# Row maxima of the first layer's attention over all 128 rows, from a zero-filled copy of each head's query

## The chip, the cores and the metric

One core of a Trainium2 chip runs the whole program as one launch. The metric is device time in microseconds (us); a kernel is run several times and the median stands for it.

## The reference, cut to what matters

Four layers, each an attention-like part and a feed-forward part on `x` of shape (4, 1024, 128), with a layer norm before each. The change lies in the attention part of the first layer:

```
q, k, v = split_heads(xn @ Wq.T), split_heads(xn @ Wk.T), split_heads(xn @ Wv.T)   # 16 heads of 64
sim  = einsum('bhid,bhjd->bhij', q, k) * 64**-0.5
e    = exp(sim - max(sim, axis=-1))
attn = e / (sum(e, axis=-1) + 1e-10)
out  = einsum('bhij,bhjd->bhid', attn, v) @ Wo.T + bo
```

For each batch, head and query the row maximum of 1024 scores has to be known before the exponentials.

## The kernel before

All of the first layer's attention is in `wide_attention`. Two heads make a group; a unit is one group of one batch, so there are 4 x 8 = 32 units, each with 16 events (`EV`), 512 in all. Numbers are carried as a high and a low f16 part.

In one event TensorE does, in program order (the loop at the end of `block.tensor`):

- `scores(e)` (L316, L317): 8 matmuls, for 256 queries and 256 keys of both heads, keys on the partitions. They read stacks `qa`, `ka`, `qb`, `kb` that SyncE builds by 12 DMAs per unit from `nat_high` and `nat_low`. The stack carries the row maximum as extra rows of `qb`, so that it is subtracted inside the matmul.
- `maximum(n, m)` (L328), 13 events ahead of the scores: for 128 queries and 512 keys, queries on the partitions, one matmul for each head into its bank of `top`. Head 0 has its 64 rows of `nat_high["q"]` and `nat_high["k"]` on partitions 0 to 63, head 1 on 64 to 127; each matmul contracts over its own 64 rows. `top` has one buffer (two banks), so each call waits on `max_done`, counted by VectorE's reduce of the call before.
- at most one side job (L344 to L365): a projection of 512 columns of q or k (`k0`, `k1`, `q0`, `q1`) or of v (`v0`, `v1`), a transpose of the merged maxima (`shift`), a transpose of the finished rows (`turn`, L362) or the output projection (`out`, L365). They share one bank, `side`, and each waits until the job before has been read. Which event has which job is fixed in `timeline()`.
- `values(e - 3)` (L383 to L387): 24 matmuls of the probabilities with v.

VectorE goes through the same events: the reduce of `top` (L501), the merge of part maxima (L506), the reading of the side job (L444 and L446 split q, k and v in a high and a low part; L465 writes the maxima into `qb`; L474 adds to the result), and once in four events the normalisation (L483 to L487). ScalarE computes the exponentials twice (L414 whole, L417 as high f16), GpSimd the low part (L527). All order is by semaphores written by hand; each engine's queue is in program order.

SyncE loads the eight weight groups one by one (L279), then, for each unit, waits until `q1` has been read and until the scores of the unit two before are done, and issues the 12 stack DMAs (L292 to L297). Before the events VectorE fills `row_max` and the ones in `kb` (L491, L492), splits the first batch's input (L432, `split(0)`), and TensorE waits for that.

Of the kernel before, what the change touches and what calls it, by code (L numbers as in the profile page):

```python
# [7 lines left out]
F16 = mybir.dt.float16  # L8
# [5 lines left out]
P = 128  # L14
B, N = 4, 1024
T = B * N
BANK = 512
# [152 lines left out]
def wide_attention(nc, stage, res_t, xn_t, w_d, w_out_d, ident_d, consts_d, scale, eps):  # L170

    GROUPS, DH = 8, 64
# [4 lines left out]
    EV = 16  # L177
# [29 lines left out]
    def max_at(e):  # L207

        m = e + 13
        return (m // EV, m % EV) if 0 <= m < ALL else None  # L210

    with ExitStack() as ctx:
        pl = Place(nc, ctx, stage)
# [8 lines left out]
        nat_high = {c: pl.sb(f"nat_high_{c}", [P, 2, N], F16) for c in "qk"}  # L222
# [6 lines left out]
        prob_whole = pl.sb("prob_whole", [P, RING, 2, 2, QQ])  # L229
        prob_high = pl.sb("prob_high", [P, RING, 2, 2, QQ], F16)  # L230
        prob_low = pl.sb("prob_low", [P, RING, 2, 2, QQ], F16)
        part_max = pl.sb("part_max", [P, 2, 2, 2, 4])
        row_max = pl.sb("row_max", [P, 2, 2, P])
        rec = pl.sb("rec", [P, 2, 4])
# [3 lines left out]
        top = pl.ps("top", [P, 2, BANK])  # L238
# [5 lines left out]
        filled = pl.sem("filled")  # L244
        x_high_done = pl.sem("x_high_done")
        x_split = pl.sem("x_split")
        w_high_done = pl.sem("w_high_done")
        w_split = pl.sem("w_split")
        stack_in = [pl.sem(f"stack_in{r}") for r in range(2)]
        side_full = pl.sem("side_full")  # L250
        act_freed = pl.sem("act_freed")
# [2 lines left out]
        max_full = pl.sem("max_full")  # L254
# [11 lines left out]
        def wait_read(eng, job):  # L266
            if job in by_act:
                eng.wait_ge(act_freed, by_act[job] + 1)
            else:
                eng.wait_ge(dve_freed, by_dve[job] + 1)  # L270

        def wait_stack(eng, n):
            eng.wait_ge(stack_in[n % 2], STACK * (n // 2 + 1))

        with nc.Block() as block:
            @block.sync
            def _(eng):
                for g in range(GROUPS):
                    eng.dma_start(w[:, g, :], w_d[g, :, :]).then_inc(w_in, 16)  # L279
                    if g == 0:  # L280
                        eng.dma_start(ident[:, :], ident_d).then_inc(const_in, 16)
                        eng.dma_start(rowmask[:, :], consts_d).then_inc(const_in, 16)
                        eng.dma_start(wo[:, :, :], w_out_d).then_inc(const_in, 16)
                    eng.wait_ge(w_in, 16 * (g + 1))
                for n in range(units):
                    r = n % 2
                    wait_read(eng, ("q1", n))
                    if n >= 2:
                        eng.wait_ge(score_full, EV * (n - 1))
                    for h in range(2):  # L290
                        own = slice(DH * h, DH * h + DH)
                        eng.dma_start(qa[0:64, r, h, :], nat_high["q"][own, r, :]).then_inc(stack_in[r], 16)  # L292
                        eng.dma_start(ka[0:64, r, h, :], nat_high["k"][own, r, :]).then_inc(stack_in[r], 16)
                        eng.dma_start(qa[64:128, r, h, :], nat_low["q"][own, r, :]).then_inc(stack_in[r], 16)
                        eng.dma_start(ka[64:128, r, h, :], nat_high["k"][own, r, :]).then_inc(stack_in[r], 16)
                        eng.dma_start(qb[0:64, r, h, :], nat_high["q"][own, r, :]).then_inc(stack_in[r], 16)
                        eng.dma_start(kb[0:64, r, h, :], nat_low["k"][own, r, :]).then_inc(stack_in[r], 16)  # L297

            @block.tensor
            def _(eng):  # L300
                eng.wait_ge(const_in, CONSTS)
                eng.wait_ge(filled, 3)

                def scores(e):
                    n, r, quarter, pair = e // EV, e // EV % 2, e % EV // 4, e % 4
# [14 lines left out]
                def maximum(n, m):  # L320
                    r, qt, c = n % 2, m // 2, m % 2
                    if m == 0:
                        wait_read(eng, ("q1", n))
                    if EV * n + m:
                        eng.wait_ge(max_done, EV * n + m)
                    for h in range(2):
                        own = slice(DH * h, DH * h + DH)
                        mm = eng.matmul(top[:, h, :], nat_high["q"][own, r, qt * P:(qt + 1) * P],  # L328
                                        nat_high["k"][own, r, c * BANK:(c + 1) * BANK], start=True, stop=True)
                    mm.then_inc(max_full, 1)  # L330

                def side_job(job):
# [58 lines left out]
                for e in range(FIRST, END):  # L391
                    if 0 <= e < ALL:
                        scores(e)
                    if max_at(e):
                        maximum(*max_at(e))
                    for job in side_at.get(e, []):
                        side_job(job)
                    if LAG <= e < ALL + LAG:
                        values(e - LAG)
# [28 lines left out]
            def _(eng):  # L428
                def split(b):
                    at = slice(b * N, (b + 1) * N)  # L430
                    eng.wait_ge(x_high_done, b + 1)
                    eng.tensor_tensor(x_low[:, at], xn_t[:, at], x_high[:, at], ALU.subtract).then_inc(x_split, 1)  # L432
# [8 lines left out]
                def halves(high, low, src):  # L441

                    parts[0] += 1
                    eng.tensor_copy(high, src).then_inc(part_done, 1)  # L444
                    eng.wait_ge(part_done, parts[0])
                    return eng.tensor_tensor(low, src, high, ALU.subtract)  # L446

                def side_job(job):
                    what, n = job
                    b, r, i = n // GROUPS, n % 2, int(what[-1])  # L450
                    eng.wait_ge(side_full, nth[job] + 1)
                    at = slice(i * BANK, (i + 1) * BANK)
                    if what[0] in "qk":
                        if what == "k0" and n >= 2:
                            wait_stack(eng, n - 2)
                            eng.wait_ge(max_full, EV * (n - 1))
                        op = halves(nat_high[what[0]][:, r, at], nat_low[what[0]][:, r, at], side[:, :])
                    elif what[0] == "v":
                        if n >= 2 and i == 0:
                            eng.wait_ge(pv_done, EV * (n - 1))  # L460
                        dst = v[:, r, 4 * i:4 * i + 4, :, :]
                        op = halves(dst[:, :, :, 0:DH], dst[:, :, :, V1 + 1:VW], side.rearrange("p (a b c) -> p a b c", a=4, b=2))
                    elif what[:5] == "shift":
                        for h in range(2):
                            op = eng.scalar_tensor_tensor(  # L465
                                out=qb[64:128, r, h, at].rearrange("p (a b) -> p a b", a=4),
                                in0=side[64:128, h * P:(h + 1) * P].unsqueeze(1).broadcast_to([64, 4, P]), scalar=-1.0,
                                in1=rowmask[64:128, 4 * i:4 * i + 4].unsqueeze(2).broadcast_to([64, 4, P]),
                                op0=ALU.mult, op1=ALU.mult)
                    else:  # L470
                        cols = slice(b * N + i * BANK, b * N + (i + 1) * BANK)
                        if n:
                            wait_read(eng, (what, n - 1))
                        op = eng.tensor_tensor(res_t[:, cols], res_t[:, cols], side[:, :], ALU.add)  # L474
                    op.then_inc(dve_freed, 1)
# [14 lines left out]

                eng.memset(row_max[:, :, :, :], 0.0).then_inc(filled, 1)  # L491
                eng.memset(kb[64:128, :, :, :], 1.0).then_inc(filled, 1)  # L492
                split(0)
                eng.wait_ge(filled, 3)
                eng.wait_ge(const_in, CONSTS)
                for e in range(FIRST, END):
                    if max_at(e):
                        n, m = max_at(e)
                        qt, c, i = m // 2, m % 2, m // 8
# [1672 lines left out]
def program(nc, d, out):  # L2172

    gates = nc.dram_tensor("gates", (SMALL_EXPERTS + 2, T), F32, kind="Internal").ap()
    with ExitStack() as ctx:
# [11 lines left out]

        layer_norm(nc, "n0", res_t, xn_t, d["avg"], d["ident"], d["bias0"])
        wide_attention(nc, "a0", res_t, xn_t, d["w_qkv0"], d["w_o0"], d["ident"], d["rowmask0"], scale=64 ** -0.5, eps=1e-10)
        with nc.sbuf_tensor("xp_t", [P, T], F32) as xp_t:  # L2190
            whole_attention(nc, "b0", res_t, xn_t, xp_t, d["w_b0"], d["bias_b0"], d["ident"])
# [122 lines left out]
```

## Time and profile before

| | |
|---|---|
| median of 3 runs | 5488.65 us (5488.7, 5464.0, 5488.65) |
| the profiled execution | 5467.94 us, its span 5466.1 us |
| mean granted TensorE clock over the span | 0.935 of 2.4 GHz |
| busy over the span | TensorE 85%, VectorE 68%, ScalarE 59%, GpSimd 35% |
| the stage of the change | about 45 to 1420 us of the span |

In the rows below times are microseconds from the start of the span. A line of the profile names the engine (PE is TensorE's matmuls, PEld its weight loads, DVE VectorE, POOL GpSimd, ACT ScalarE, SPq SyncE's queue), the line of the kernel, the operation, the tiles written and read, and the shape. `64*128` or `128*128` ahead of a matmul's shape is the part of the array that it uses, rows by columns. Matmuls are pipelined: their starts say how they follow each other, their ends are modelled. A merged row carries a count, as x2.

### The profile page before, as it was taken

Reading aid. Unit: us, or ns where it says so; the run is one execution under the profiler, and the core shown is the slowest. Engines: PE = TensorE matmul, PEld = TensorE weight load, DVE = VectorE, ACT = ScalarE, POOL = GpSimd, SP = SyncE. Lnnn points to the kernel's source line nnn. Section 1 sums busy time; section 2 is a strip of 40 time slices with the busy share of each in tenths; the row PEclk is TensorE's granted clock in tenths of the full one; section 3 lists DMA queues with packets and bytes.
Section 4 is the critical chain, followed back from the end, with each engine's and each line's share of the span. In section 5 each row is a group of like instructions: output and inputs, shape, how many; then the busy total and the mean of one; then the engine's idle time right before and its main releaser. Section 6 shows DMA issues by size and latency. Waiting matters only on the chain. (4 is left out here: it accounts for less than half of the span.)

```text
span 5466.1 us, 91488 instructions
## 1 busy us (share of the span) xinstructions
PE 4642.9 (85%) x35498; PEld 2460.2 (45%) x35498; DVE 3722.6 (68%) x4525; ACT 3199.9 (59%) x4303; POOL 1918.1 (35%) x994
## 2 busy tenths in 40 slices
PE   6999999999888996888877998888699776658888
PEld 3666666666664441121213444776444322223333
DVE  6888888888446766888984775444477544467777
ACT  3777777777536763767774775444277422235554
POOL 3888888888402221000001231000022210036666
PEclk7999999999998997999997999999799878679999
DMA  2211121111001101000001110111111000045554
GB/s 56 47 38 37 37 48 37 37 41 44 4 1 67 69 20 41 23 25 28 12 9 54 64 58 14 52 52 52 51 46 61 31 8 4 1 109 124 124 124 98
DMA packets 85638, 252.25 MB, mean 46 GB/s; under 512 B 18052, under 2 KB 30500, under 8 KB 73188
## 3 DMA queue, kind: packets, MB, share of 16 engines
q1 hardware_dynamic: 85311, 247.65, 16.4%
q8 instruction: 234, 3.83, 0.3%
q14 instruction: 93, 0.76, 0.0%
HBM read 166.42 MB, written 11.98 MB: 33 GB/s over the span
## 5 line engine op out<-in xcount | busy, mean ns | idle before, releaser
L527 POOL TENSOR_TENSOR a_prob_low<-a_prob_whole,a_prob_high 128x1024 f16<-128x1024 f32 x512 | 1085.2, 2131 | 276.7 <-ACT a_prob_high L417 275.8
L2149 DVE TENSOR_TENSOR e_low<-e_whole,e_high 128x1024 f16<-128x1024 f32 x400 | 696.0, 1761 | 287.8 <-ACT e_high L2107 287.6
L501 DVE TENSOR_REDUCE a_part_max<-a_top 128x2 f32<-128x1024 f32 x512 | 626.3, 1223 | 218.4 <-PE a_top L328 212.5
L414 ACT ACTIVATE a_prob_whole<-a_score 128x1024 f32<-128x1024 f32 x512 | 525.6, 1027 | 332.6 <-PE a_score L317 320.6
L775 ACT ACTIVATE a_prob<-a_score 128x512 f32<-128x512 f32 x1024 | 533.0, 603 | 254.5 <-PE a_score L719 254.4
L806 DVE TENSOR_REDUCE a_part_max<-a_side 128x2 f32<-128x1024 f32 x512 | 595.1, 1220 | 83.9 <-PE a_side L690 83.9
L2104 ACT ACTIVATE e_whole<-e_hidden,e_bias 128x1024 f32<-128x1024 f32 x400 | 445.7, 1114 | 219.2 <-PE e_hidden L2055 127.0
L2132 POOL TENSOR_TENSOR all_res_t<-all_res_t,e_gated 128x1024 f32<-128x1024 f32 x100 | 238.9, 2389 | 819.6 <-DVE e_gated L2158 819.6
L417 ACT ACTIVATE a_prob_high<-a_score 128x1024 f16<-128x1024 f32 x512 | 522.0, 1019 | 0.0
L316 PE MATMUL a_score<-a_qa,a_ka 128*128 128x256 f16 x2048 | 476.2, 273 | 0.0
L317 PE MATMUL a_score<-a_qb,a_kb 128*128 128x256 f16 x2048 | 476.1, 273 | 0.0
L1912 POOL TENSOR_TENSOR e_scaled<-e_acted,e_gate 128x512 f32<-128x512 f32 x264 | 381.1, 1457 | 193.7 <-DVE e_acted L1930 167.4
L2107 ACT ACTIVATE e_high<-e_hidden,e_bias 128x1024 f16<-128x1024 f32 x400 | 443.2, 1108 | 0.0
L383 PE MATMUL a_o_ps<-a_v,a_prob_high 128*128 128x65 f16 x4096 | 428.2, 193 | 6.3 <-POOL a_prob_low L527 3.4
L385 PE MATMUL a_o_ps<-a_v,a_prob_high 128*128 128x64 f16 x4096 | 427.0, 194 | 0.0
L387 PE MATMUL a_o_ps<-a_v,a_prob_low 128*128 128x65 f16 x4096 | 424.6, 192 | 0.0
L2117 POOL TENSOR_TENSOR e_w_low<-e_w,e_w_high 128x1024 f16<-128x1024 f32 x25 | 74.9, 2997 | 969.5 <-ACT e_w_high L2083 969.5
L383 PEld LDWEIGHTS a_o_ps<-a_v,a_prob_high 128*128 128x128 f16 x4096 | 376.1, 96 | 85.8 <-DVE a_tokens L487 35.4
L385 PEld LDWEIGHTS a_o_ps<-a_v,a_prob_high 128*128 128x128 f16 x4096 | 377.8, 97 | 26.9 <-issue 10.9
L387 PEld LDWEIGHTS a_o_ps<-a_v,a_prob_low 128*128 128x128 f16 x4096 | 378.0, 98 | 0.0
L1934 DVE TENSOR_TENSOR e_low<-e_scaled,e_high 128x512 f16<-128x512 f32 x264 | 252.6, 957 | 140.4 <-ACT e_high L1887 140.4
L2053 PE MATMUL e_out<-e_high,e_w_high 128*128 128x512 f16 x800 | 304.7, 381 | 46.1 <-DVE e_low L2149 46.1
(312 smaller groups left out, 10097.9 us busy)
## 6 DMA issues: line engine op xcount, KB each, us to landing
e_gate<-gates SPq DMA_DIRECT2D x132, 512.0 KB, 9.9
e_gate<-gates SPq DMA_DIRECT2D x25, 2048.0 KB, 7.2
a_ka<-a_nat_high_k SPq DMA_DIRECT2D x128, 128.0 KB, 2.4
a_xb<-all_xn_t SPq DMA_DIRECT2D x32, 512.0 KB, 3.3
e_w<-in_w_moe SPq DMA_DIRECT2D x25, 512.0 KB, 7.7
a_qa<-a_nat_high_q SPq DMA_DIRECT2D x64, 128.0 KB, 2.4
a_qa<-a_nat_low_q SPq DMA_DIRECT2D x64, 128.0 KB, 2.4
a_qb<-a_nat_high_q SPq DMA_DIRECT2D x64, 128.0 KB, 2.4
```

What stands on the lines that cost most here:

```text
L316: eng.matmul(score[:, e % 2, h, i, :], ka[:, r, h, keys], qa[:, r, h, qs], start=True, stop=False)
L317: mm = eng.matmul(score[:, e % 2, h, i, :], kb[:, r, h, keys], qb[:, r, h, qs], start=False, stop=True)
L383: eng.matmul(o_ps[:, at:at + V1], high, v[:, r, kt, h, 0:V1], start=(pair == 0 and i == 0 and h == 0 and t == 0), stop=False, skip_group_c ...
L385: eng.matmul(o_ps[:, at:at + DH], high, v[:, r, kt, h, V1 + 1:VW], start=False, stop=False, skip_group_check=True)
L387: mm = eng.matmul(o_ps[:, at:at + V1], low, v[:, r, kt, h, 0:V1], start=False, stop=last, skip_group_check=True)
L414: eng.activation(prob_whole[:, e % RING, :, :, :], score[:, e % 2, :, :, :], ACT.Exp, scale=scale)
L417: eng.activation(prob_high[:, e % RING, :, :, :], score[:, e % 2, :, :, :], ACT.Exp, scale=scale).then_inc(exp_done, 1)
L501: eng.tensor_reduce(part_max[:, i, c, :, qt % 4], top[:, :, :], AX.X, ALU.max).then_inc(max_done, 1)
L527: eng.tensor_tensor(prob_low[:, e % RING, :, :, :], prob_whole[:, e % RING, :, :, :], prob_high[:, e % RING, :, :, :], ALU.subtract).then_ ...
L775: eng.activation(prob[:, e % RING, h, :], score[:, step % SLOTS, :], ACT.Exp).then_inc(exp_done, 1)
L806: op = eng.tensor_reduce(part_max[:, qt // 4, c, 2 * pair:2 * pair + 2, 24 + qt], side, AX.X, ALU.max)
L2149: eng.tensor_tensor(low[:, s % HR, :], whole[:, s % 2, :], high[:, s % HR, :], ALU.subtract).then_inc(low_done, 1)
```

## The change

A new f16 buffer `lone` has, for each of the two unit buffers and each head, 128 partitions by 1024 columns. It is filled with zeros once by VectorE, before `split(0)`. For each unit SyncE copies each head's 64 rows of high q into that head's own plane by one DMA, as soon as `q1` has been read and the maxima of the unit two before are done, and ahead of its wait for the scores. `maximum` then takes all 128 rows of `lone` and of `nat_high["k"]`; the other head's rows of k meet zeros. Its first call of a unit waits for the two DMAs in place of the read of `q1`. VectorE waits for them too before it overwrites the buffer two units later, and `filled` counts four.

```diff
+        lone = pl.sb("lone", [P, 2, 2, N], F16)
...
+        lone_in = [pl.sem(f"lone_in{r}") for r in range(2)]
...
                 for n in range(units):
                     r = n % 2
                     wait_read(eng, ("q1", n))
+                    if n == 0:
+                        eng.wait_ge(filled, 4)
+                    if n >= 2:
+                        eng.wait_ge(max_full, EV * (n - 1))
+                    for h in range(2):
+                        own = slice(DH * h, DH * h + DH)
+                        eng.dma_start(lone[own, r, h, :], nat_high["q"][own, r, :]).then_inc(lone_in[r], 16)
                     if n >= 2:
                         eng.wait_ge(score_full, EV * (n - 1))
...
-                eng.wait_ge(filled, 3)
+                eng.wait_ge(filled, 4)
...
                     if m == 0:
-                        wait_read(eng, ("q1", n))
+                        eng.wait_ge(lone_in[r], 32 * (n // 2 + 1))
                     if EV * n + m:
                         eng.wait_ge(max_done, EV * n + m)
                     for h in range(2):
-                        own = slice(DH * h, DH * h + DH)
-                        mm = eng.matmul(top[:, h, :], nat_high["q"][own, r, qt * P:(qt + 1) * P],
-                                        nat_high["k"][own, r, c * BANK:(c + 1) * BANK], start=True, stop=True)
+                        mm = eng.matmul(top[:, h, :], lone[:, r, h, qt * P:(qt + 1) * P],
+                                        nat_high["k"][:, r, c * BANK:(c + 1) * BANK], start=True, stop=True)
                     mm.then_inc(max_full, 1)
...
                             wait_stack(eng, n - 2)
+                            eng.wait_ge(lone_in[r], 32 * (n // 2))
                             eng.wait_ge(max_full, EV * (n - 1))
...
                 eng.memset(kb[64:128, :, :, :], 1.0).then_inc(filled, 1)
+                eng.memset(lone[:, :, :, :], 0.0).then_inc(filled, 1)
                 split(0)
-                eng.wait_ge(filled, 3)
+                eng.wait_ge(filled, 4)
```

## Rows read from the trace of the kernel before

**Rows 1.** Windows: busy us of each engine, granted clock (PEclk), DMA share, GB/s.
```profile
50.00:103.00 53.00, 26.35 (x94) 8.51 (x94) 37.35 (x42) 9.71 (x13) 6.38 (x7) 0.50 0.35 86
100.00:1390.00 1290.00, 1247.53 (x18354) 895.31 (x18353) 1058.13 (x1475) 989.34 (x1051) 1048.28 (x495) 1.00 0.17 39
```

**Rows 2.** Waits, 100 to 1390 us: waiter, releaser, total us, times, longest us.
```profile
DVE a_part_max L501 <- PE a_top L328: 206.9, 250, 1.5
PEld a_top L328 <- issue: 104.4, 493, 0.6
```

**Rows 3.** Timeline, event without side job: start, us, instruction, [idle before, its releaser].
```profile
939.26 0.27 PE L317 MATMUL a_score<-a_qb,a_kb 128*128 128x256 f16 x1
...
939.47 0.39 PE L328 MATMUL a_top<-a_nat_high_k,a_nat_high_q 64*128 64x512 f16 x2
...
939.79 0.20 PE L383 MATMUL a_o_ps<-a_v,a_prob_high 128*128 128x65 f16 x1
...
939.90 1.23 DVE L501 TENSOR_REDUCE a_part_max<-a_top 128x2 f32<-128x1024 f32 x1 [0.80 <-PE a_top L328]
...
941.50 0.39 PE L328 MATMUL a_top<-a_nat_high_k,a_nat_high_q 64*128 64x512 f16 x2
```

**Rows 4.** Timeline of TensorE behind the last maxima of the stage.
```profile
1401.23 0.27 PE L317 MATMUL a_score<-a_qb,a_kb 128*128 128x256 f16 x1
1401.34 0.38 PE L358 MATMUL a_side<-a_ident,a_row_max 128*128 128x128 f32 x2
```

**Rows 5.** Timeline of TensorE: a projection of three full-array matmuls, and what follows.
```profile
958.48 0.39 PE L344 MATMUL a_side<-a_x_high,a_w_high 128*128 128x512 f16 x1
...
959.14 0.19 PE L383 MATMUL a_o_ps<-a_v,a_prob_high 128*128 128x65 f16 x1
```

**Rows 6.** Timeline of one unit: four reduces that idled, and who waits behind them.
```profile
950.18 1.23 DVE L501 TENSOR_REDUCE a_part_max<-a_top 128x2 f32<-128x1024 f32 x1 [1.42 <-PE a_top L328]
...
952.78 0.30 PEld L365 LDWEIGHTS a_side<-a_mixed,a_wo 128*128 128x128 f32 x2 [0.24 <-DVE a_v L446]
...
955.87 1.23 DVE L501 TENSOR_REDUCE a_part_max<-a_top 128x2 f32<-128x1024 f32 x1 [0.68 <-PE a_top L328]
...
958.47 0.10 PEld L344 LDWEIGHTS a_side<-a_x_high,a_w_high 128*128 128x128 f16 x1 [0.26 <-DVE a_nat_low_k L446]
...
961.27 1.23 DVE L501 TENSOR_REDUCE a_part_max<-a_top 128x2 f32<-128x1024 f32 x1 [0.17 <-PE a_top L328]
...
964.08 0.39 PE L344 MATMUL a_side<-a_x_high,a_w_high 128*128 128x512 f16 x1 [0.18 <-DVE a_nat_low_q L446]
...
969.90 1.23 DVE L501 TENSOR_REDUCE a_part_max<-a_top 128x2 f32<-128x1024 f32 x1 [1.54 <-PE a_top L328]
...
972.51 1.13 PE L365 MATMUL a_side<-a_mixed,a_wo 128*128 128x512 f32 x2 [0.36 <-DVE a_qb L465]
...
991.97 1.23 DVE L501 TENSOR_REDUCE a_part_max<-a_top 128x2 f32<-128x1024 f32 x1 [1.43 <-PE a_top L328]
```

**Rows 7.** Timeline of the run-up, before the body of the stage.
```profile
47.43 3.47 DVE L492 MEMSET a_kb<- 64x4096 f16 x1 [0.91 <-issue]
...
64.39 0.60 PE L328 MATMUL a_top<-a_nat_high_k,a_nat_high_q 64*128 64x512 f16 x2 [1.51 <-DVE a_nat_low_q L446]
...
66.53 0.60 SPq L294 DMA_DIRECT2D a_qa<-a_nat_low_q  x1
66.81 3.50 DVE L432 TENSOR_TENSOR a_x_low<-all_xn_t,a_x_high 128x1024 f16<-128x1024 f32 x3 [2.47 <-ACT a_x_high L408]
...
70.22 1.22 DVE L501 TENSOR_REDUCE a_part_max<-a_top 128x2 f32<-128x1024 f32 x1
...
73.95 0.61 PE L328 MATMUL a_top<-a_nat_high_k,a_nat_high_q 64*128 64x512 f16 x2 [1.85 <-DVE a_part_max L501]
...
74.60 1.23 DVE L501 TENSOR_REDUCE a_part_max<-a_top 128x2 f32<-128x1024 f32 x1 [0.71 <-PE a_top L328]
```

**Rows 8.** DMA issues: what, queue, count, KB each, median us to landing.
```profile
a_qa<-a_nat_high_q SPq DMA_DIRECT2D x64, 128.0 KB, 2.4
```

## The prediction

> **What bounds the kernel now.** The change touches one stage, the first layer's attention, so the page's shares over the whole span say little about it; the page's chain lies in the last stages and never gets here. I therefore cut the stage out with the view of windows. From 100 to 1390 us TensorE is busy for 1247.5 of 1290 us at a granted clock of 1.00 (its upper level, 2.4 GHz), VectorE for 1058, GpSimd for 1048, ScalarE for 989; from 50 to 103 us the clock is 0.50 (1.2 GHz) and TensorE is busy half the time [rows 1]. So the body is bound by TensorE and the run-up by round trips. The view of waits then tells how tight the body is: VectorE waits 206.9 us for the maxima (250 times), and TensorE's weight loads stand 104.4 us before L328 with no releaser, 493 times, 0.21 us each [rows 2]. The second is the thing that the change is about, the first what I come back to.
>
> The timeline shows one event without a side job [rows 3]. The last score matmul starts at 939.26, the two 64-row maxima together at 939.47 (one merged row, x2), the next full-array matmul at 939.79. Score matmuls follow each other every 0.11 us. After the last maximum of the stage, where no maxima stand between, the next full-array matmul comes 0.11 us behind the last score [rows 4]. So entering the 64-row form costs 0.21 - 0.11 = 0.10 us. A full-array 128x512 f16 matmul is followed by the next after 0.22 us: L344 at 958.48 to L383 at 959.14 is 0.66 over three, 0.217 each [rows 5]. The pair of maxima, which share one such time, needs 0.32 until the next: leaving costs another 0.10.
>
> **The change on TensorE.** Before: 0.21 + 0.32 = 0.53 us from the last score to what follows the maxima. After: all operands have 128 rows, so I put no switch there: 0.11 + 2 x 0.217 = 0.544. That is +0.014 per event. The two switches saved (0.20) are almost exactly paid for by the second pass of 512 columns (0.217). The rows are read at 0.01, so the bounds are 0 and 0.024.
>
> **The change on VectorE: the maxima come later.** Before, the reduce starts 939.90 - 939.26 = 0.64 us after the last score, 0.43 after the pair's start [rows 3]. After, the second maximum starts at 0.11 + 0.217 = 0.327, and with the same 0.43 behind it the reduce starts at 0.757: 0.117 later, 0.103 more than TensorE itself moves. Bounds: 0.10 to 0.13, by the rounding of these rows.
>
> Who waits for that? I walked through the 16 events of one unit, 41.8 us long (the reduce at 950.18 is back at 991.97 [rows 6], and the other units repeat it), noting ahead of each reduce whether VectorE idled for the maxima, and after each pair whether TensorE then waits for what VectorE does behind that reduce. There are four such places [rows 6]: the reduce at 969.90 idled 1.54, and L365 at 972.51 waits for the shift behind it; the one at 950.18 idled 1.42, and L365 at 952.78 waits for v behind it; 955.87 (0.68) holds back L344 at 958.48 through nat_low_k; 961.27 (0.17) holds back L344 at 964.08 through nat_low_q. At each, TensorE is moved on by VectorE's 0.103. In eight of the other events TensorE pays its own 0.014: four without a side job, the two behind which v is projected or a shift turned, and two of the four whose projection hardly waits. In the last four the 0.014 vanishes, because TensorE already waits there for a VectorE chain that began with a reduce that had not idled. Per unit: 4 x 0.103 + 8 x 0.014 = 0.52 us; with the upper values 4 x 0.11 + 8 x 0.024 = 0.63. About 31 units run in the body: **+16 us, up to +20**.
>
> Does the next maximum still find its bank free? Behind an event without side job the reduce ends at 939.90 + 1.23 = 941.13, and the next pair starts 2.03 us after this one, at 941.50. Afterwards the first maximum comes 0.10 earlier against the last score, the reduce 0.117 later, so 0.37 shrinks to some 0.16. It still fits.
>
> **Here the Trainium skill would have it otherwise.** L344, L345 and L346 stand 0.217 us apart at granted clock 1.00 [rows 5]. The Trainium skill, "TensorE: Matmul & The Clock Gate", section "Back-to-back issue gap", gives about 131 ns per 512-column matmul in a real stream of loads and matmuls and says that 216 ns over-counts. The trace does not agree. By 0.131 the sum on TensorE would be 0.11 + 0.26 - 0.53 = -0.16 per event instead of +0.014, on the way to rival three.
>
> **The run-up.** The new memset writes 4096 f16 per partition, as that of kb does, which took 3.47 us [rows 7]; it stands ahead of split(0), which starts TensorE. So the first projections are 3.5 us later. Nothing covers that at first, but VectorE later idles 2.47 us for ScalarE's x_high at 66.81 [rows 7], and ScalarE doesn't depend on the memset: 1.0 us is left. The first maximum, which started at 64.39 on the read of q1 before, now waits for two DMAs: q1 is read at 64.39 + 3.5 = 67.9, SyncE issues at 0.6 us each [rows 7], the second lands 2.4 us [rows 8] after its issue, at about 70.9; two passes of 0.43 in the slow clock and the way to the reduce bring 72.0, against 70.22 before [rows 7]: +1.8. The second pass (0.43 there, the 0.217 at half the rate) reaches the end only where VectorE idles for the maxima, as from 73.95 to 74.60 [rows 7]; five reduces of the run-up idle so, 0.71 each: 5 x 0.43 = 2.1. Together **+4 us**; bounds 2 (if the memset and the DMAs are hidden whole) to 8 (if the two DMAs take twice as long to land, and their issue shows too).
>
> **What is hidden.** From the second unit on the two lone DMAs (64 issues in all, 128 KB each) leave SyncE ahead of its wait for the scores, eight events (some 20 us) before the first maximum that needs them, against 0.6 + 0.6 + 2.4 = 3.6 us. They delay no stack DMA, for those stand behind the scores anyway. DMA is 0.17 busy in the body [rows 1], and the 16 MB more change that by little. The added waits (max_full on SyncE, lone_in on VectorE) are met long before. If this cover were gone, each unit would lose up to 3.6 us at its first maximum.
>
> **The sum.** 16 + 4 = +20 us (0.37%). The profiled execution took 5467.9 us, its span 5466.1, so 1.8 lies around it: 5488 by its own. The three timed runs stand at two levels, 5464 and 5489, with the median on the upper, 20.7 above the profiled one. Put on both levels the +20 gives 5484 and 5509; I predict the middle, 5498. The likeliest case alone reaches from 5478 to 5515.
>
> **Rivals.**
> 1. *TensorE alone pays.* If the reduce's start hangs on less than the second matmul's full time, the four places keep their time and only 12 x 0.014 x 31 = 5 us and the run-up's 4 are left: +9, 5477 to 5498. For it: a 17 to 30 ns error in a row read at 10 ns would take a quarter of the effect; against: the reduce begins 0.43 after the pair in every event that I read.
> 2. *The gaps stay (clearly slower).* If the 0.21 ahead of the pair and the 0.10 behind it belong to the semaphore wait at L328 or to its weight loads and not to the 64-row form, the second pass comes on top: +0.216 per event on TensorE and +0.21 at the reduce. Through the same walk eight waits swallow part of it and 2.2 us per unit remain: 31 x 2.2 + 5 = +73, 5541 to 5562. It decides at the first event of the body: L317 to L328 still 0.21. For it: every such gap stands at a wait. Against: the turned shift and the values wait on semaphores too and follow without a gap [rows 4, 5].
> 3. *Overlapping passes (faster).* If two full-array passes overlapped as far as the half-array pair does, 0.11 + 0.217 = 0.33 would stand where 0.53 did: up to 0.20 gained in the eight events in which TensorE doesn't wait for VectorE, 31 x 1.6 = 50 less the run-up's 4, so -46 at most, 5422 to 5443. For it: the pair's two starts fall into one row. Against: L344 to L346 take a full 0.217 each [rows 5], in 120 such groups.
> 4. *The next maximum waits for its bank*, if the reduce starts 0.16 later than I think: a few hundredths in four events per unit, +5 on top of the forecast.
>
> **How the numbers follow.** Forecast 0.62, rival one 0.13, two 0.14, three 0.03, four 0.04, and 0.04 for something else of either sign. Changes of 0.5% (27 us) are about what a measurement of this kernel can tell. Slower by more: all of rival two, half of four, and near a third of the forecast, by its upper sizes and the two levels: 0.37. Faster by more: rival three and a little else, 0.05. The rest, 0.58, is the same. The range goes from 5468, below which only rival three and lucky levels lie, to 5545, which takes in the lower end of rival two.
>
> **What would show it.** L328 as a 128*128 form with 0.11 ahead of it and 0.22 behind each; reduces 0.12 later after the last score; the waits for nat_low_k, nat_low_q, v and qb longer by 0.1 at the four places; VectorE's idle before the reduce longer by some 20 us or more; a unit of 42.3 instead of 41.8 us; the first reduce near 72. If L317 to L328 stays 0.21, or the unit changes by more than 1 us, I am wrong.

## The result, and the profile after

The changed kernel takes 5488.4 us in the median of 22 runs, the kernel before 5466.8 in 22 runs: ratio 1.0037, 95% interval 1.0025 to 1.005, so 14 to 27 us more. A second set, on another occasion, gave 1.0027 (1.0011 to 1.0043). Forecast were +20 us, 0.37%, and 5498 us within 5468 to 5545; the change is slower, by 0.3 to 0.4%.

Where it lies is read from the traces. From its first weight DMA to the first instruction of the next stage the attention takes 1406.0 us, against 1391.2: +14.8. The start (from the first DMA to the reduce that belongs to event 0 of the first unit, the 14th of the stage) grows by 1.1, which is within what the start varies by from trace to trace, as told below; the body from there to the last reduce grows by 13.1, the end by 0.6. One unit takes 42.22 us against 41.79, mean of 29.

Windows of the changed kernel, as in [rows 1]:

```profile
50.00:103.00 53.00, 29.26 (x100) 10.33 (x101) 37.66 (x43) 10.21 (x14) 9.31 (x8) 0.61 0.39 92
100.00:1390.00 1290.00, 1257.53 (x18179) 954.26 (x18177) 1044.10 (x1460) 979.32 (x1041) 1036.89 (x490) 1.00 0.20 45
```

TensorE is fuller (1257.5 us) and gets through fewer instructions (18179 against 18354): the same work at a slower pace. Here is one event without a side job, which answers to [rows 3]:

```profile
947.12 0.27 PE L326 MATMUL a_score<-a_qb,a_kb 128*128 128x256 f16 x1
...
947.23 0.59 PE L336 MATMUL a_top<-a_nat_high_k,a_lone 128*128 128x512 f16 x2
...
947.66 0.19 PE L391 MATMUL a_o_ps<-a_v,a_prob_high 128*128 128x65 f16 x1
...
947.86 1.23 DVE L511 TENSOR_REDUCE a_part_max<-a_top 128x2 f32<-128x1024 f32 x1 [0.81 <-PE a_top L336]
```

Both gaps are gone: 0.11 us ahead of the maxima, and 0.43, two full passes, to what follows. From the last score to the next matmul it is 0.54 us, 0.53 before; to the reduce 0.74, 0.64 before. The four places, as in [rows 6]:

```profile
958.13 1.23 DVE L511 TENSOR_REDUCE a_part_max<-a_top 128x2 f32<-128x1024 f32 x1 [1.47 <-PE a_top L336]
...
960.73 0.70 PE L373 MATMUL a_side<-a_mixed,a_wo 128*128 128x512 f32 x1
...
963.92 1.23 DVE L511 TENSOR_REDUCE a_part_max<-a_top 128x2 f32<-128x1024 f32 x1 [0.79 <-PE a_top L336]
...
966.53 0.39 PE L352 MATMUL a_side<-a_x_high,a_w_high 128*128 128x512 f16 x1
...
969.43 1.23 DVE L511 TENSOR_REDUCE a_part_max<-a_top 128x2 f32<-128x1024 f32 x1 [0.27 <-PE a_top L336]
...
972.24 0.39 PE L352 MATMUL a_side<-a_x_high,a_w_high 128*128 128x512 f16 x1 [0.17 <-DVE a_nat_low_q L454]
...
978.16 1.23 DVE L511 TENSOR_REDUCE a_part_max<-a_top 128x2 f32<-128x1024 f32 x1 [1.65 <-PE a_top L336]
...
980.78 0.70 PE L373 MATMUL a_side<-a_mixed,a_wo 128*128 128x512 f32 x1 [0.40 <-DVE a_qb L474]
...
1000.34 1.23 DVE L511 TENSOR_REDUCE a_part_max<-a_top 128x2 f32<-128x1024 f32 x1 [1.46 <-PE a_top L336]
```

The reduce at 958.13 is back at 1000.34, after 42.21 us, and the reader of the side job still follows it by the old 2.60 us (958.13 to 960.73; before 950.18 to 952.78): the chain behind the reduce is unchanged, it only begins later. The waits of TensorE for these four, of before and of after (us in total, times, longest):

```profile
PEld a_side L365 <- DVE a_qb L465: 20.4, 31, 0.7
...
PEld a_side L344 <- DVE a_nat_low_k L446: 14.6, 60, 0.3
PEld a_side L344 <- DVE a_nat_low_q L446: 14.1, 30, 0.5
...
PEld a_side L365 <- DVE a_v L446: 7.3, 30, 0.2
```

```profile
DVE a_part_max L511 <- PE a_top L336: 218.0, 248, 1.7
...
PEld a_side L373 <- DVE a_qb L474: 26.7, 30, 0.9
PEld a_side L352 <- DVE a_nat_low_k L454: 23.0, 60, 0.5
...
PEld a_side L352 <- DVE a_nat_low_q L454: 19.8, 30, 0.7
...
PEld a_side L373 <- DVE a_v L454: 13.0, 30, 0.4
```

All four have grown, together from 56.4 to 82.5 us. These are idle times of the weight loads, which also hold part of the longer maxima ahead of them; what TensorE's matmuls lose is less. Counted from the second maximum to the next matmul, and beyond the time that the form itself takes (0.32 us before, 0.22 after), they wait 0.09, 0.09, 0.09 and 0.13 us longer per unit, 0.40 together. VectorE's idle time before the reduce grew from 206.9 [rows 2] to 218.0 us. The 104.4 us of gaps ahead of the maxima [rows 2] are gone (two full passes stand in their place), and the maxima hardly wait for their bank:

```profile
PEld a_top L336 <- DVE a_part_max L511: 1.3, 3, 0.7
```

The run-up, as in [rows 7]:

```profile
45.67 3.47 DVE L501 MEMSET a_kb<- 64x4096 f16 x1 [0.91 <-issue]
...
49.63 1.76 DVE L502 MEMSET a_lone<- 128x2048 uint32 x1 [0.49 <-issue]
...
64.72 1.18 SPq L296 DMA_DIRECT2D a_lone<-a_nat_high_q  x2
...
65.52 3.50 DVE L440 TENSOR_TENSOR a_x_low<-all_xn_t,a_x_high 128x1024 f16<-128x1024 f32 x3 [0.88 <-ACT a_x_high L416]
...
67.72 1.03 PE L336 MATMUL a_top<-a_nat_high_k,a_lone 128*128 128x512 f16 x2 [4.53 <-DMA a_lone<-a_nat_high_q]
...
68.93 1.22 DVE L511 TENSOR_REDUCE a_part_max<-a_top 128x2 f32<-128x1024 f32 x1
```

This execution's attention began 1.8 us earlier in the span (44.09 against 45.86), so the first reduce comes 0.5 us later within the stage (24.84 against 24.36). As before [rows 7], it follows VectorE's split of `x_low` without idle time, and that split waits for ScalarE's `x_high`, which stands behind the last of the eight weight groups. The fill and the two copies of `lone` are thus hidden behind the loading of the weights.

### The profile page after: what moved, and what is told of

Same layout as the page of the kernel before. It is cut to its first block and busy times, and to the rows that moved or that the text cites. A ratio compares the mean times of both kernels' runs of the same rounds, so it can differ in the third digit from the quotient of the medians.

```text
span 5472.8 us, 91585 instructions
## 1 busy us (share of the span) xinstructions
PE 4658.5 (85%) x35498; PEld 2526.9 (46%) x35498; DVE 3722.9 (68%) x4526; ACT 3198.6 (58%) x4303; POOL 1918.4 (35%) x994
```

## Experiments

Ratios are to the kernel before, run beside them, with the 95% interval; the unit is the mean of 29 from each trace (41.79 before, 42.22 after), the stage the whole attention (1391.2 before, 1406.0 after).

**Copies alone.** The changed kernel with the old `maximum`:

```diff
-                        mm = eng.matmul(top[:, h, :], lone[:, r, h, qt * P:(qt + 1) * P],
-                                        nat_high["k"][:, r, c * BANK:(c + 1) * BANK], start=True, stop=True)
+                        own = slice(DH * h, DH * h + DH)
+                        mm = eng.matmul(top[:, h, :], nat_high["q"][own, r, qt * P:(qt + 1) * P],
+                                        nat_high["k"][own, r, c * BANK:(c + 1) * BANK], start=True, stop=True)
```

> The kernel before with the change's buffer, its zero fill, its 64 copies and their waits, but with the maxima still taken from 64 rows in pairs as before. Theory (the second pass makes the reduce late): the copies are hidden, so the unit stays 41.8 us, the gap ahead of L328 stays 0.21 us, and the time is that of the kernel before plus the run-up's 1 us: ratio 1.000, within 0.2%. Rival (the copies, their queue or the extra DMA traffic cost the time): the unit is near 42.2 us and the ratio near 1.0037.

Ratio 0.9995 (0.9982 to 1.0008), unit 41.78, stage 1391.4. The copies, the fill and the waits cost the body nothing, and the gap is where it was:

```profile
DVE a_part_max L512 <- PE a_top L337: 206.6, 249, 1.5
PEld a_top L337 <- issue: 104.4, 493, 0.6
```

**The changed kernel again.**

> The changed kernel once more, as the control of this set. In its first trace the attention stage grew by 14.8 us (unit 41.79 to 42.22 us), while the medians of 22 runs each lie 21.6 apart. Theory: the stage is all there is, the rest is the scatter of the runs: ratio 1.0027 (+15 us). Rival: something of the change also slows the later stages: ratio 1.004 or more, and the stretch behind the attention longer than the 4029 us of before in its profile too.

Ratio 1.0027 (1.0011 to 1.0043). This profile has the same stage, 1406.5 us, unit 42.20, but a span of 5501.3 against 5472.8. What follows the attention, from its end to the end of the span, in the first trace and in this one:

```profile
1451.00:5472.00 4021.00, 3298.68 (x16330) 1508.87 (x16330) 2601.82 (x2963) 2158.72 (x3191) 815.58 (x461) 0.92 0.17 48
```

```profile
1451.00:5501.00 4050.00, 3324.02 (x16329) 1514.81 (x16330) 2601.27 (x2963) 2158.60 (x3191) 815.81 (x461) 0.92 0.16 48
```

The same instructions take 29 us more, with TensorE busy 25 us more. In the 14 traces of this study that rest takes 4017 to 4049 us and goes with the time spent at the lower clock in it, 597 to 688 us (correlation 0.99); the changed kernel stands near both ends. So the stage's +14.8 is what the change is shown to cost, and 14.8 lies inside both intervals. For the median's other 7 us the runs' own clocks help. Over the 89 runs of the kernel before whose granted clock is on record and the 34 of the changed kernel, a run is some 4 us shorter for each 0.001 of mean clock, and at equal clock the changed kernel is 18.5 us longer. An estimated 3 of these come from a clock that is higher inside its attention (55 us at the lower level in the traces, 61 before, and 15 us more at the upper one). So nearly all of the 7 us goes with the clock of the runs, and nothing here shows that the change slows the later stages.

**The two forms mixed.** Only the first head in 128 rows:

```diff
-                    for h in range(2):
-                        mm = eng.matmul(top[:, h, :], lone[:, r, h, qt * P:(qt + 1) * P],
-                                        nat_high["k"][:, r, c * BANK:(c + 1) * BANK], start=True, stop=True)
+                    mm = eng.matmul(top[:, 0, :], lone[:, r, 0, qt * P:(qt + 1) * P],
+                                    nat_high["k"][:, r, c * BANK:(c + 1) * BANK], start=True, stop=True)
+                    mm = eng.matmul(top[:, 1, :], nat_high["q"][64:128, r, qt * P:(qt + 1) * P],
+                                    nat_high["k"][64:128, r, c * BANK:(c + 1) * BANK], start=True, stop=True)
```

> The changed kernel, but only the first head's maxima take 128 rows; the second head's are a 64-row matmul behind it. Theory (the gaps belong to the change of form): 0.11 us from the last score to the first maximum, 0.22 + 0.10 from there to the 64-row one, 0.32 from that to what follows: 0.74 in all against 0.53 and 0.54, and the unit grows by some 2.2 us to 44.0, about +70 us. Rival (the gap belongs to the semaphore wait or the weight loads in front of the maxima): 0.21 ahead of the first maximum, 0.22 between the two, 0.32 or less behind.

```profile
1004.66 0.27 PE L326 MATMUL a_score<-a_qb,a_kb 128*128 128x256 f16 x1
1004.76 0.38 PE L335 MATMUL a_top<-a_nat_high_k,a_lone 128*128 128x512 f16 x1
1005.08 0.39 PE L337 MATMUL a_top<-a_nat_high_k,a_nat_high_q 64*128 64x512 f16 x1
1005.39 0.39 PE L353 MATMUL a_side<-a_x_high,a_w_high 128*128 128x512 f16 x1
```

The gap has moved from the wait to the change of form: 0.10 (as between scores) ahead of the first maximum, which still has the semaphore wait; 0.32 = 0.22 + 0.10 ahead of the 64-row one, which has none; 0.31 behind. Unit 43.97, stage +72 us, as expected; the time is of a single run, 5531.8. The gaps belong to the form, and rival two is out.

**Maxima first.** `maximum` ahead of `scores` in TensorE's loop, in both forms:

```diff
+                    if max_at(e):
+                        maximum(*max_at(e))
                     if 0 <= e < ALL:
                         scores(e)
-                    if max_at(e):
-                        maximum(*max_at(e))
```

> The changed kernel with the maxima of an event issued ahead of its scores, not behind them. VectorE then gets the maxima some 0.88 us of scores earlier against the side job that waits for the work behind the reduce. Theory (late reads decide): TensorE's waits for nat_low_k, nat_low_q, v and qb (1.8 to 2.2 us per unit) mostly go, the unit falls to 40.0 to 41.2 us, the time is 20 to 50 us below the kernel before's or at least below the changed one's: ratio 0.991 to 0.998. Rival (TensorE's own columns decide): the unit stays at 42.2 us and the ratio at 1.003 to 1.004.

> The kernel before (64-row pairs, no copies) with the maxima of an event issued ahead of its scores. Theory (late reads decide): with the waits gone, only TensorE's own difference is left between the two forms, about 0.01 us per event, so this kernel and the changed one with the maxima first differ by less than 0.2 us per unit (under 6 us in all), against 0.43 us per unit in the old order; ratio to the kernel before 0.990 to 0.997. Rival (the second pass costs as much wherever it stands): it is 0.4 us per unit, 13 us in all, faster than the changed one with the maxima first.

Both expectations failed. 128 rows: 1.0035 (1.002 to 1.005), unit 42.20; 64 rows: 1.0007 (0.9991 to 1.0022), unit 41.85. Nothing was gained, and the forms differ by 0.35 us, not by under 0.2. The waits changed place. The maxima now wait for the reduce that frees their bank, which they did not in the old order. First the 128-row trace, then the 64-row one:

```profile
DVE a_part_max L511 <- PE a_top L336: 125.7, 187, 1.3
PEld a_top L336 <- DVE a_part_max L511: 23.3, 64, 2.2
```

```profile
PEld a_top L328 <- DVE a_part_max L501: 24.0, 79, 0.6
```

The reduce thus meets TensorE at another point in both forms, so this pair doesn't decide between the theories. The next four runs do.

**Late reduces by themselves.** The kernel before with a fill on VectorE between the wait and the reduce. TensorE's work is untouched; W is 64, then 160, and the events are those of the four places, or the four without a side job (12 to 15):

```diff
+        late = pl.sb("late", [P, W])
...
                         eng.wait_ge(max_full, EV * n + m + 1)
+                        if m in (3, 5, 7, 10):
+                            eng.memset(late[:, :], 0.0)
```

> The kernel before, with a fill of 128x64 numbers on VectorE between the wait for the maxima and the reduce, in four events of each unit: those of the four places (shift, second half of v, first half of k, first half of q), where VectorE had idled and TensorE waits for what follows. TensorE's own work is unchanged; VectorE does some 0.1 to 0.14 us more in each, in time in which it idled. Theory (a reduce that starts late at these places moves TensorE): about four times the delay, less some 0.05, so 0.35 to 0.5 us per unit, unit 42.15 to 42.3 us, ratio 1.002 to 1.003. Rival (TensorE's own columns made the change's time, the late reads hide): unit 41.8 us, ratio 1.000.

> The same fills, as many, in the four events of each unit in which VectorE also idled for the maxima but no side job of TensorE waits behind the reduce (the four without a side job). Theory: the delay is lost in the idle time that follows, unit 41.8 us (within 0.05), ratio 1.000. Rival (any late reduce, or any added work on VectorE, costs its time, for instance through the one buffer of the maxima): 0.35 to 0.5 us per unit here too.

With W = 64 the fill takes 0.112 us, but the reduce starts 0.08 before its end and takes 1.16 in place of 1.23, so its end moves by 0.010 only. Units 41.82 and 41.79; ratios 1.0006 (0.999 to 1.0021) and 1.0016 (0.9999 to 1.0032). The dose was too small for the times, though the unit moved by 0.033, about four times 0.010, in the first and by 0.002 at most in the second.

> As the first kernel with fills in the four places, but 128x160 in place of 128x64, since the small fill moved the reduce's end by only 0.010 us (the rest of it lay beside the reduce's own start) and the unit by 0.033. The reduce's end should move by about 0.11 us, as much as in the changed kernel, with TensorE's work that of before. Theory (late reads at these places move TensorE): four times that less 0.05, unit 42.15 to 42.25 us, ratio 1.002 to 1.003. Rival (they hide, TensorE's own columns make the change's time): unit 41.8 to 41.85 us, ratio 1.000.

> The same 128x160 fills in the four events without a side job. Theory: they are lost in idle time, unit 41.8 us (within 0.05), ratio 1.000. Rival (added time on VectorE costs wherever it stands): unit 42.2 us here too.

With W = 160 the reduce's end comes 0.110 us later after the last score, in the changed kernel 0.104 later. Four places, then four events without a side job; each with its return one unit on:

```profile
959.67 0.19 DVE L503 MEMSET a_late<- 128x160 f32 x1 [1.49 <-PE a_top L329]
959.78 1.16 DVE L504 TENSOR_REDUCE a_part_max<-a_top 128x2 f32<-128x1024 f32 x1
...
1002.01 1.16 DVE L504 TENSOR_REDUCE a_part_max<-a_top 128x2 f32<-128x1024 f32 x1
```

```profile
936.25 0.19 DVE L503 MEMSET a_late<- 128x160 f32 x1 [0.76 <-PE a_top L329]
936.36 1.16 DVE L504 TENSOR_REDUCE a_part_max<-a_top 128x2 f32<-128x1024 f32 x1
...
978.15 1.16 DVE L504 TENSOR_REDUCE a_part_max<-a_top 128x2 f32<-128x1024 f32 x1
```

42.23 us per unit in the first, 41.79 in the second; stage 1406.4 and 1391.3; ratios 1.0029 (1.0008 to 1.005) and 1.0003 (0.999 to 1.0015). In the first kernel the four events behind the delayed reduces are longer by 0.106, 0.108, 0.112 and 0.110 us (mean of 29 units, from one pair of maxima to the next), and no other event changes by more than 0.003. So a delay of 0.11 in the four places is enough for the whole of the change's time without touching TensorE; the same delay in the four other events is free. This is shown, and it rules out rival one, in which TensorE alone pays.

**One pass.**

```diff
-                    for h in range(2):
+                    for h in range(1):
...
-                        eng.activation(prob_whole[:, e % RING, :, :, :], score[:, e % 2, :, :, :], ACT.Exp, scale=scale)
+                        eng.activation(prob_whole[:, e % RING, :, :, :], score[:, e % 2, :, :, :], ACT.Exp, scale=scale / 16)
...
-                        eng.tensor_reduce(part_max[:, i, c, :, qt % 4], top[:, :, :], AX.X, ALU.max).then_inc(max_done, 1)
+                        eng.tensor_reduce(part_max[:, i, c, :, qt % 4], top[:, 0, :].unsqueeze(1).broadcast_to([P, 2, BANK]), AX.X, ALU.max).then_inc(max_done, 1)
```

> The changed kernel with the second head's pass left out: the reduce reads the first head's bank twice, the second head's maxima are replaced by the first's, and the exponents are scaled down to stay finite. The second pass costs 0.216 us of TensorE and makes the reduce as much later. Theory (by the same walk as the forecast, with 0.20 less on TensorE and 0.11 less at the reduce than in the kernel before): unit 41.8 - 1.25 = 40.5 us, some 39 us below the kernel before, ratio 0.993. Rival (VectorE or ScalarE bounds the unit): unit not under 41.4 us, ratio 0.997 to 1.000.

The second exponential is scaled in the same way. Unit 41.35, ratio 0.9988 (0.997 to 1.0006): far from the theory's 40.5 and next to the rival's 41.4. The pass is worth 0.87 us per unit against the changed kernel, not 1.7, because a wait that was not there before ends last in 29 units:

```profile
PE a_o_ps L391 <- issue: 30.4, 29, 1.1
```

The view names no releaser, but the timeline holds it. One such wait, the 29 being alike:

```profile
809.55 0.42 DVE L496 TENSOR_TENSOR a_tokens<-a_o_ps,a_rec 128x256 f32<-128x256 f32 x1
...
810.08 0.19 PE L391 MATMUL a_o_ps<-a_v,a_prob_high 128*128 128x65 f16 x1 [1.05 <-issue]
```

`values` waits there for two engines: for GpSimd's low part, whose instruction ended 0.86 us before the matmul, and for VectorE, which must have read the sums of the four events before; its last read (L496) ended 0.10 us before, in all 29. So VectorE's normalisation ends this wait, which is the rival's engine.

**Two side jobs moved**, in the kernel before and in the changed one:

```diff
-            at.setdefault(start + 12, []).append(("turn0", n))
-            at.setdefault(start + 14, []).append(("out0", n))
+            at.setdefault(start + 15, []).append(("turn0", n))
+            at.setdefault(start + 17, []).append(("out0", n))
```

> The kernel before (64-row pairs) with two side jobs of each unit moved to later events: the first turn from the 12th to the 15th event, the first output projection from the 14th to the 17th, events that had no side job. TensorE waited 0.42 us for the first and 0.43 for the second, in both behind reads of VectorE. Theory (these waits are on the path, and the events without a side job have room): up to 0.8 us less per unit, unit 41.0 to 41.4 us, ratio 0.995 to 0.998. Rival (GpSimd, at 2.13 us per event the slowest, or VectorE takes over in the events of 2.03 us): unit 41.6 us or more, ratio 0.999 to 1.000.

> The changed kernel (128 rows) with the same two side jobs moved. One of the four places (the output projection behind the shift) is then gone, three are left. Theory: the 128-row form costs three late reads and TensorE's 0.01 per event, 0.3 us per unit more than the kernel with moved jobs and 64 rows, against 0.43 in the old places; ratio to the kernel before 0.997 to 1.001. Rival (the form costs the same wherever the jobs stand): 0.43 us per unit.

64 rows: 0.993 (0.9916 to 0.9943), 5431 us, faster than both kernels; one unit:

```profile
927.00 1.23 DVE L501 TENSOR_REDUCE a_part_max<-a_top 128x2 f32<-128x1024 f32 x1 [1.42 <-PE a_top L328]
...
967.63 1.23 DVE L501 TENSOR_REDUCE a_part_max<-a_top 128x2 f32<-128x1024 f32 x1 [1.43 <-PE a_top L328]
```

Unit 40.63: 1.16 us less, more than the two waits of 0.85 and than the 0.8 that was expected at most; the rest lies in the first three events of the unit, where the wait ahead of the shift falls from 0.39 to 0.06. 128 rows: 0.9975 (0.9958 to 0.9992), unit 41.13. The form costs 0.50 us per unit here; 0.30 was expected with three places, 0.43 by the rival. Neither holds as a whole. The three places that are left cost 0.10 each, as expected. Two new ones come in, 0.10 ahead of the shift and 0.22 in an event in which the maxima now wait for their bank (0.34 in the view's idle time):

```profile
PEld a_top L336 <- DVE a_part_max L511: 11.2, 33, 0.7
```

Three other events become shorter, by 0.16 together.

## Why the prediction was right

- *The block on TensorE.* 0.544 us forecast, 0.54 measured; the gaps belong to the form, as the mixed kernel shows. The matmuls behind the pair follow each other a little closer too (the two transposes of the shift by 0.11 in place of 0.16, a projection's first two by 0.216 in place of 0.227 where nothing holds them up), so an event without a side job grew by 0.004, not by 0.014.
- *The late reduce.* 0.117 forecast, 0.104 measured: the second pass is read 0.417 after its start, not 0.43.
- *The four places* were the right path. The events behind them are longer by 0.10, 0.11, 0.10 and 0.15 us, 0.46 per unit, where the forecast had 0.41; the fills show that late reduces there make such a growth by themselves. The other twelve events are together 0.03 shorter. The term that was too large is TensorE's own, 8 x 0.014 = 0.11, which came to nothing: 13 us in the body, not 16.
- *The run-up failed in size and in its path*: not 4 us. "The new memset writes 4096 f16 per partition, as that of kb does, which took 3.47 us": it went through as 2048 words of 32 bits in 1.76. Up to the first reduce 1.8 was forecast; the two traces of the changed kernel have 0.5 and 1.7, but a trace of the kernel before with the small fills, none of which stands ahead of that reduce, has 2.0. In each the reduce follows the split of `x_low`, and so the loading of the weights, and not the memset or the two DMAs. From there to the reduce of event 0 the second pass was to cost 2.1; it is 0.6 and 0.3. It was priced at the slow clock throughout, while the granted clock of 50 to 103 us is 0.61 and 0.60 in the two traces, 0.50 before. What raised it is not shown.
- *What was hidden* stayed hidden: copies alone, 0.9995. The copies are 8 MB by their row (64 x 128 KB), not 16, and the DMA share rose from 0.17 to 0.20.
- *Rival three* is out: the two passes of the changed kernel start 0.216 us apart (median of 490) at granted clock 1.00, so they don't overlap. The Trainium skill, "TensorE: Matmul & The Clock Gate", section "Back-to-back issue gap", gives about 131 ns per 512-column matmul in a real stream of loads and matmuls. The trace still does not agree.
- *Rival four* did not come: the maxima waited for their bank three times, 1.3 us in all. With the side jobs moved they did, 0.22 per unit.
- *Signs.* The unit (42.3 forecast), the gaps and the four waits came as written. VectorE's idle time before the reduce grew by 11 us, not by 20, and the first reduce stands at 68.93, not near 72.
- *The sum and the base.* That +20 met the medians' +21.6 is in part luck: the stage grew by 14.8, 5 less than the sum, and the rest goes with the clock of the runs. 5498 as the middle of two levels was 10 us high, since the 22 runs spread without two levels and the median of before fell to 5467.

## What to carry to other kernels

A switch of form and its gap can be bought off by a second full pass at almost no cost on the engine that does it (0.54 us against 0.53 here), and still cost time, because the result is ready one pass later: price the moment at which the reader can start, not only the busy time. Then ask of each late reader whether anybody waits behind it; a fill of known length ahead of the reader, in chosen events, answers that on the chip. Where a bound engine waits in fixed places of a written schedule, moving the jobs there (0.7% here) was worth more than the form of the matmul.

## What the runs showed of the hardware

- At granted clock 1.00, entering a 64-row matmul from 128-row ones cost 0.10 us and leaving it 0.10, each about half of a 512-column pass (0.216).
- A fill of f16 zeros over 128 partitions ran as 32-bit words in 1.76 us, one of f16 ones over 64 partitions as 16-bit in 3.47, with the same 4096 numbers per partition; no run tells which of these differences decides.
- On VectorE the first 0.08 us of a reduce lies beside the end of the fill ahead of it; 0.112 us of fill moved the reduce's end by 0.010, 0.192 us by 0.110.
- The same 4 ms of later stages took between 4017 and 4049 us in 14 traces, and the longer the granted clock stood at its lower level in them (597 to 688 us), the longer they took.
